# Dst placing in src order with the source's attention scalars carried along, and a reworked last layer

## What was changed

The src read-back becomes a stage of its own ahead of the dst placing. It keeps four words of each edge in src order, and makes the digits of dst and a row number of 16 bits from them. The dst placing then goes over the 104 groups of src slots. Each tile of these belongs to one node tile, so the scalars of its sources are looked up from that tile alone: SP fetches the tile's rows of 8 scalars, VectorE compares the row numbers, TensorE turns the result and multiplies, and ScalarE copies the 8 scalars behind the edge's four words. A scattered row grows from 4 to 12 words (from 2 to 4 in the src placing), and empty src slots are scattered to an upper half of the dst slots that nobody reads. The read-back of the dst slots splits 12 words, on VectorE and ScalarE. Layer 0's lookup stage and the store of its scalars are gone; layer 1's lookup stays. In the last layer ScalarE applies the normalization in one step, VectorE writes the projected rows straight into the sums, so that the reload goes, and the selection matrix is made in eight pieces for a group of eight tiles, as layer 2's was already.

```diff
-        dve.tensor_scalar(self.idx[:, j, :], self.pos[:, :], MIDDLE, None, ALU.add).then_inc(self.s_idx, 1)
+        if self.slot_base is None:
+            dve.tensor_scalar(self.idx[:, j, :], self.pos[:, :], MIDDLE, None, ALU.add).then_inc(self.s_idx, 1)
+        else:
+            dve.tensor_tensor(self.idx[:, j, :], self.pos[:, :], self.slot_base[:, bass.ds(g * U, U)], ALU.add) \
+                .then_inc(self.s_idx, 1)
...
+    def act_stage(self, act, pay, g, j):
         wait(act, self.s_scat[j], quarters(g, j, 16 * U))
-        act.copy(self.stage[:, j, :, :], self.edges.pay[:, bass.ds(g * U, U), self.words]).then_inc(self.s_stage, 1)
-    def pool_body(self, pool, g, j):
+        act.copy(self.stage[:, j, :, 0:4], pay[:, bass.ds(g * U, U), :]).then_inc(self.s_stage, 1)
+    def pool_body(self, pool, g, j, steps=1):
         pool.wait_ge(self.s_idx, g + 1)
-        pool.wait_ge(self.s_stage, g + 1)
...
     def sp_load(self, sp):
-        sp.dma_start(self.back[:, :, :, :].rearrange("r k e w -> r k (e w)"),
-                     self.slots_dram.rearrange("(k r e) w -> r k (e w)", r=SB, e=P)).then_inc(self.s_back, 16)
+        rows = self.slots_dram[0:ST * P, :].rearrange("(k r e) w -> r k (e w)", r=SB, e=P)
+        for part in range(2):
+            sp.dma_start(self.back[:, 4 * part:4 * part + 4, :, :].rearrange("r k e w -> r k (e w)"),
+                         rows[:, 4 * part:4 * part + 4, :]).then_inc(self.s_back[part], 16)
...
+class Resorted:
+    def __init__(self, s):
+        self.pay = s.sb("pay2", [P, ST, 4])
+        self.digits = [s.sb(f"dst_{x}", [P, ST], F16) for x in ("hi", "lo")]
+        self.row16 = s.sb("row16", [P, ST], F16)
+        self.iota_row = s.sb("iota_row", [P, P, 2], F16)
+        self.slot_base = s.sb("slot_base", [P, ST])
+def read_back_first(nc, c, order, slots_dram, again):
     with ExitStack() as ctx:
+        s = Scope(nc, ctx, "back_src")
+        def targets(w, a, b):
+            return [again.pay[:, a:b, w]] + ([order.words[w - 2][:, a:b]] if w >= 2 else [])
+        rb = ReadBack(s, order, 4, slots_dram, targets)
+        digit = s.sb("digit", [P, 2, ST], U32)
+        away = s.sb("away", [P, ST], I32)
+        none = s.sb("none", [P, ST])
+        s_away, s_digit, s_none = s.sem("away"), s.sem("digit"), s.sem("none")
...
+            def _(dve):
+                dve.tensor_copy(again.iota_row[:, :, :], c.iota[:, :].unsqueeze(2).to_broadcast([P, P, 2]))
...
+                rb.dve_all(dve)
+                dve.tensor_scalar(digit[:, 0, :], dst[:, :], LO_BITS, None, ALU.logical_shift_right).then_inc(s_digit, 1)
+                dve.tensor_scalar(digit[:, 1, :], dst[:, :], LO - 1, None, ALU.bitwise_and).then_inc(s_digit, 1)
+                dve.tensor_scalar(none[:, :], order.key[:, :], 0.0, 1024.0, ALU.min, ALU.mult).then_inc(s_none, 1)
+                dve.wait_ge(s_none, 1)
+                dve.wait_ge(s_digit, 1)
+                dve.tensor_tensor(again.digits[0][:, :], none[:, :], digit[:, 0, :], ALU.add).then_inc(s_none, 1)
+                dve.wait_ge(s_away, 2)
...
+class SourceScalars:
...
+        self.nc, self.c, self.order, self.again, self.heads, self.pl = nc, c, order, again, heads, pl
+        self.sel = s.sb("sel", [P, 2, U // 2, P, 2], F16)
+        self.sel_t = s.sb("sel_t", [P, 2, U, P])
+        self.own = s.sb("own", [P, 4, U, heads])
+        self.turned = ps[:, 6, :].bitcast(F16).rearrange("p (u e) -> p u e", u=U)
...
+    def sp_own(self, sp, g, j):
+        wait(sp, self.s_look, g - 3)
+        for q in range(U // PACK):
+            for k, tile in enumerate(tile_registers(self.nc, sp, self.order, g, q)):
+                sp.dma_start(self.own[:, j, q * PACK + k, :],
+                             self.c.att[:, bass.ds(tile, 1), 0:self.heads].squeeze(1)).then_inc(self.s_own[j], 16)
+    def dve_rows(self, dve, g, j):
+        wait(dve, self.s_turned, g - 1)
+        one_hot(dve, (self.again.iota_row,), (self.again.row16,), self.s_row_hot, (self.sel,), g, j % 2)
+    def pe_turn(self, pe, g, j):
+        pe.wait_ge(self.s_row_hot, g + 1)
+        wait(pe, self.s_sel_t, g)
+        hold(pe, self.s_held)
+        for u in range(U):
+            mm = pe.transpose(self.turned[:, u, :], column(self.sel, j % 2, u), self.c.ident16[:, :])
+        mm.then_inc(self.s_turned, 1)
+    def pe_look(self, pe, g, j):
+        pe.wait_ge(self.s_sel_t, g + 1)
+        pe.wait_ge(self.s_own[j], quarters(g, j, 16 * U, 1))
+        wait(pe, self.pl.s_stage, 2 * g)
+        for u in range(U):
+            mm = pe.matmul(self.look[:, u, :], self.sel_t[:, j % 2, u, :], self.own[:, j, u, :], start=True, stop=True)
+        mm.then_inc(self.s_look, 1)
+    def act_turned(self, act, g, j):
+        act.wait_ge(self.s_turned, g + 1)
+        wait(act, self.s_look, g - 1)
+        act.copy(self.sel_t[:, j % 2, :, :], self.turned[:, :, :]).then_inc(self.s_sel_t, 1)
+    def act_stage(self, act, g, j):
+        self.pl.act_stage(act, self.again.pay, g, j)
+        act.wait_ge(self.s_look, g + 1)
+        act.copy(self.pl.stage[:, j, :, 4:4 + self.heads], self.look[:, :, :]).then_inc(self.pl.s_stage, 1)
...
+def place_second(nc, c, edges, again, by_src, heads, slots_dram):
+    with ExitStack() as ctx:
+        s = Scope(nc, ctx, "place1")
+        ps = s.psum("ps", [P, 8, 512])
+        pl = Placing(s, c, edges, 1, again.digits, SG, 4 + heads, slots_dram, ps, again.slot_base)
+        sc = SourceScalars(s, nc, c, by_src, again, heads, pl, ps)
+        with nc.Block() as block:
+            @block.sync
+            def _(sp):
+                groups4(sp, SG, lambda g, j: sc.sp_own(sp, g, j))
+            @block.vector
+            def _(dve):
+                def body(g, j):
+                    pl.dve_body(dve, g, j)
+                    sc.dve_rows(dve, g, j)
+                edge_groups(dve, SG, body)
+                pl.dve_end(dve)
+            @block.tensor
+            def _(pe):
+                def body(g, j):
+                    pl.pe_body(pe, g, j)
+                    sc.pe_turn(pe, g, j)
+                    if started(g, 1):
+                        sc.pe_look(pe, g - 1, (j - 1) % 4)
+                edge_groups(pe, SG, body)
+                pl.pe_end(pe)
+                sc.pe_look(pe, SG - 1, (SG - 1) % 4)
+            @block.scalar
+            def _(act):
+                def body(g, j):
+                    pl.act_body(act, g, j)
+                    if started(g, 1):
+                        sc.act_stage(act, g - 1, (j - 1) % 4)
+                    sc.act_turned(act, g, j)
+                edge_groups(act, SG, body)
+                sc.act_stage(act, SG - 1, (SG - 1) % 4)
+            @block.gpsimd
+            def _(pool):
+                edge_groups(pool, SG, lambda g, j: pl.pool_body(pool, g, j, steps=2))
                 pl.pool_end(pool)
...
+                def store(j, k):
                     sp.wait_ge(s_rows, j + 1)
-                    sp.dma_start(table_dram[bass.ds(j * P, P), :], rows[:, k, :]).then_inc(s_out[k], 16)
+                    sp.dma_start(table_dram[bass.ds(j * P, P), :],
+                                 c.acc[:, bass.ds(j, 1), 0:D].rearrange("p a d -> p (a d)")).then_inc(s_out, 16)
...
+                def turned(j, k):
+                    act.wait_ge(s_tr, j + 1)
+                    wait(act, s_mm, j - 1)
+                    for half in range(2):
+                        act.activation(h_t[:, k, half, :], ps[:, k, half * P:(half + 1) * P], ACT.Identity,
+                                       bias=offset[:, half:half + 1], scale=gain[:, half:half + 1]).then_inc(s_ht, 1)
...
-                def turned(j, k):
-                    dve.wait_ge(s_tr, j + 1)
-                    wait(dve, s_mm, j - 1)
-                    for half in range(2):
-                        ins = dve.tensor_scalar(h_t[:, k, half, :], ps[:, k, half * P:(half + 1) * P],
-                                                cols[:, 2, half:half + 1], gain[:, half:half + 1],
-                                                ALU.subtract, ALU.mult)
-                        ins.then_inc(s_half, 1)
-                    for half in range(2):
-                        dve.wait_ge(s_half, 2 * j + half + 1)
-                        ins = dve.tensor_scalar(h_t[:, k, half, :], h_t[:, k, half, :], cols[:, 1, half:half + 1], None,
-                                                ALU.add)
-                    ins.then_inc(s_ht, 1)
+                dve.tensor_tensor(offset[:, :], cols[:, 2, :], gain[:, :], ALU.mult).then_inc(s_offset, 1)
+                dve.wait_ge(s_offset, 1)
+                dve.tensor_tensor(offset[:, :], cols[:, 1, :], offset[:, :], ALU.subtract).then_inc(s_offset, 1)
...
-                def select(g, j):
-                    wait(dve, s_agg, (g - 1) * U if started(g, 2) else 0)
+                def select(g, j, u):
+                    row = order.row[:, bass.ds(g * U + u, 1)]
                     if norm is None:
```

(177 more changed lines are left out.)

142 lines of the change are left out of this document (67 added, 75 removed).

## What the kernel has to compute

```python
# layer 0 (h = relu(layernorm(x)))
xh = (h @ W).reshape(N, 8, 32)
a_src = einsum('nhd,hd->nh', xh, att_src)        # 8 scalars of each node
a_dst = einsum('nhd,hd->nh', xh, att_dst)
e = leaky_relu(a_src[src] + a_dst[dst], 0.2)     # src, dst with a loop for each node
alpha = exp(e - segment_max(e, dst)[dst]); alpha = alpha / segment_sum(alpha, dst)[dst]
out = segment_sum(xh[src] * alpha[:, :, None], dst) + bias
# layer 3
xb = (h - running_mean) * rsqrt(running_var + BN_EPS) * gamma + beta
g = xb @ weight
out = relu(segment_sum(dinv[src] * dinv[dst] * g[src], dst) + bias)
```

## Where the time went without the edit

| | before |
|---|---|
| time, median of 3 | 9350.78 us (9350.19 to 9351.66) |
| the profiled execution's own time | 9353.75 us |
| span of the profile | 9352.0 us |
| granted TensorE clock, mean | 0.766 |
| busy PE / DVE / ACT / POOL | 6032.2 / 4910.4 / 1983.3 / 5552.7 us |
| DMA | 645.16 MB, 525,294 packets |

### Its profile

The page is one execution under the profiler, slowest core; times in us unless marked ns, Lnnn a source line. Parts: engine busy times, 40 slices in busy tenths (PEclk is TensorE's granted clock), DMA queues, the critical chain, the costliest instruction groups (busy, mean ns, idle before and its releaser), DMA issues. The chain is left out here.

```text
span 9352.0 us, 141516 instructions
## 1 busy us (share of the span) xinstructions
PE 6032.2 (65%) x29487; PEld 4227.5 (45%) x29487; DVE 4910.4 (53%) x11112; ACT 1983.3 (21%) x5020; POOL 5552.7 (59%) x5751
## 2 busy tenths in 40 slices
PE   6566555554662888856718888499975555455553
PEld 5455444442331666635616656344434444344443
DVE  7544343336983666656926666622235555644444
ACT  1123221110012555522115555212110000100000
POOL 3777677776753777723747777300027777277775
PEclk6767666667985888878958888699987767777776
DMA  1000000000002344421004333333333333333334
GB/s 49 1 4 14 17 2 2 2 2 12 7 5 69 106 107 106 107 33 32 4 13 106 104 105 105 75 146 154 149 130 103 104 103 103 85 99 99 99 99 97
DMA packets 525294, 645.16 MB, mean 69 GB/s; under 512 B 356302, under 2 KB 411098, under 8 KB 518554
## 3 DMA queue, kind: packets, MB, share of 16 engines
q0 software_dynamic: 236608, 441.64, 18.3%
q1 hardware_dynamic: 288602, 202.57, 6.8%
HBM read 469.59 MB, written 164.60 MB: 68 GB/s over the span
## 5 line engine op out<-in xcount | busy, mean ns | idle before, releaser
L1626 POOL DMA_INDIRECT sum_rows<-rows,sum_idx x3328 | 3216.4, 966 | 2296.7 <-DMA sum_idx<-c_by_dst_src_rel 986.1
L1697 PE MATMUL sum_ps<-sum_rows,sum_sel 128*128 128x256 f32 x3328 | 1226.2, 548 | 1024.3 <-DMA sum_rows<-rows,sum_idx 1024.3
L1697 PEld LDWEIGHTS sum_ps<-sum_rows,sum_sel 128*128 128x128 f32 x3328 | 940.6, 290 | 1310.2 <-issue 829.5
L1805 PE MATMUL sum_ps<-sum_rows,sum_sel 128*128 128x264 f32 (+1 forms) x3328 | 1255.3, 510 | 309.9 <-DVE layer_acc L1850 286.3
L1673 DVE TENSOR_TENSOR c_acc<-c_acc,sum_ps 128x256 f32 x1664 | 700.4, 421 | 1144.3 <-PE sum_ps L1697 968.8
L1160 POOL DMA_INDIRECT look_ring<-small,look_idx x736 | 714.9, 971 | 529.9 <-DMA look_idx<-c_by_src_dst 282.9
L1805 PEld LDWEIGHTS sum_ps<-sum_rows,sum_sel 128*128 128x128 f32 x3328 | 685.5, 238 | 728.8 <-DVE layer_acc L1850 366.6
L377 POOL DMA_INDIRECT slots_by_src<-place_stage,place_idx x784 | 764.5, 975 | 375.1 <-issue 234.0
L1842 DVE TENSOR_TENSOR sum_rows<-sum_rows 128x256 f32<-128x256 f32 x1664 | 701.1, 422 | 544.0 <-DMA sum_rows<-rows,sum_idx 542.7
L377 POOL DMA_INDIRECT slots_by_dst<-place_stage,place_idx x784 | 755.2, 963 | 252.5 <-issue 231.9
L2099 PE MATMUL proj_ps<-proj_w,proj_h_t 128*128 128x512 f32 x1960 | 851.2, 593 | 0.1
(11 more groups left out here) (317 smaller groups left out, 8636.1 us busy)
## 6 DMA issues: line engine op xcount, KB each, us to landing
rows<-proj_stage SPq DMA_DIRECT2D x49, 2560.0 KB
sum_rows<-rows,sum_idx POOLq DMA_INDIRECT x3328
slots_by_src<-place_stage,place_idx POOLq DMA_INDIRECT x784
slots_by_dst<-place_stage,place_idx POOLq DMA_INDIRECT x784
rows<-proj_rows SPq DMA_DIRECT2D x98, 128.0 KB
look_ring<-small,look_idx POOLq DMA_INDIRECT x736
sum_own<-layer_pair SPq DMA_DIRECT2D x416, 8.0 KB
sum_own<-layer_pair SPq DMA_DIRECT2D x416, 4.0 KB
```

Of the source, the lines that this page charges most:

```text
L1626: pool.indirect_dma_start(rows[:, j % 2, u, 0:D], None, table_dram, bass.IndirectOffsetOnAxis(ap=idx[:, j, u:u + 1], axis=0)).then_inc(s_g ...
L1697: pe.matmul(ps[:, u % BANKS, 0:D], sel[:, j % 2, u, :], rows[:, j % 2, u, :], start=True, stop=True).then_inc(s_agg, 1)
L1805: pe.matmul(ps[:, BANK0 + u % BANKS, 0:W], sel[:, j, u, :], rows[:, j % 2, u, 0:W], start=True, stop=True).then_inc(s_agg, 1)
```

## Timing with the edit

The edit saved 5.5% of the run time.

| | before | after |
|---|---|---|
| time, median | 9351.22 us (4 runs, 9350.19 to 9353.25) | 8841.29 us (4 runs, 8837.92 to 8843.30) |
| ratio | | 0.9454, 95% interval 0.9438 to 0.9470 |
| span of the profile | 9352.0 us | 8836.2 us |
| granted TensorE clock, mean | 0.766 | 0.757 |
| busy PE / DVE / ACT / POOL | 6032.2 / 4910.4 / 1983.3 / 5552.7 us | 6005.6 / 4502.2 / 2099.7 / 5142.5 us |

What follows compares the result with a forecast made beforehand. GpSimd was taken to pace dst placing, and GpSimd and VectorE to bind layer 0's lookup. Gains of 412 us (layer 0), 25 (reload), 8 (projecting), 45 (last sum) and 6 (attention table) sum to 496: 8,855 us, between 8,800 and 8,925.

Steps and rivals of the forecast that it cites:

- the lookup stage of layer 0: Layer 0 lookup, removed: 416 gathers at 1.279 us, about 532 us, running to 2,740.
- The forecast's second half: Dst placing: with the added lookup work, a group's chain of 8.6 us stays behind GpSimd.
- this chain: Dst placing group: 16 small products and two ScalarE copies more make an estimated chain of 8.6 us.
- The way to a slower kernel: Dst placing: lookups join a group's serial chain, over 15 us instead of 10.1; total about 9,380 us; chance of slower 0.02.
- Dst placing itself: Dst placing: from 784 to 832 scatters at the same pace, some 60 us more.
- The src read-back: Ahead of dst placing instead of inside src placing: about 45 us more, judged by the dst one's 35 us.
- The read-back of twelve words: Dst read-back after dst placing: twelve words add about 15 us.
- The attention table: Attention table no longer stored: some 6 us less.
- The reload: Last layer: the reload of 6,272 KB at 332 GB/s and its waits go, about 25 us less.
- The projection: Last layer: projecting gains about 8 us.
- The last sum: Last layer's sum: selection in eight pieces makes it resemble layer 2's, about 45 us less over 832 gathers.

## Afterwards

### Why the prediction was right, and where a size was off

The forecast was 8,855 us, a gain of 496 us; the kernel took 8,841.3 us against 9,351.2, a gain of 510 us. That it came so close is in part luck: stage by stage the forecast missed by 45 us to one side, more than half of it at the src read-back, and by 25 us to the other.

**Main cause: the lookup stage of layer 0, 542 us long, is gone, and the same lookup is now hidden in a stage that GpSimd paces.** The forecast took 532 us for the stage, the time of its gathers. In the profile its whole stretch, 2,203.2 to 2,745.5 us, has no counterpart after; the 10 us more lie ahead of the first gather and behind the last. From the timeline of the kernel before (start, length, engine):

```profile
2205.75 0.98 POOL L1160 DMA_INDIRECT look_ring<-small,look_idx  x1 [23.39 <-DMA look_idx<-c_by_dst_src]
...
2737.44 0.94 POOL L1160 DMA_INDIRECT look_ring<-small,look_idx  x1 [0.30 <-issue]
...
2745.55 0.23 DVE L1382 COPY max_stage<-c_by_dst_dst 128x128 f32<-128x128 f32 x1 [0.87 <-PEq L77]
```

The three stretches that grew, dst placing and the two read-backs, took 114 us of this back.

The forecast's second half, that the lookups stay hidden in dst placing, is shown from two sides. From 1,300 to 2,200 us the profile after names no wait but issue ahead of GpSimd's scatters, while ScalarE waits 5.2 us in each group for buffers of landed scatters. And with half of the scatters left out a group took 8.33 us, with the lookups left out too it took 5.16 us; with all eight scatters it takes 10.26. So the lookups put 3.2 us on a group's chain, 349 us in all by the two stage lengths (899 and 550 us), a lower granted clock included (0.75 against 0.90). All of this fits under the scatters, with 1.9 us a group to spare at a clock of 0.75 and 1.5 us at 0.70, where the chain took 8.8 us. In the kernel after the clock was 0.59 from 1,700 to 2,200 us and the scatters kept their pace; how long the chain is by itself at that clock no run shows. The forecast had put this chain at 8.6 us without a sum for what the lookups add, so that it came so near is in part luck. The way to a slower kernel that it named, a chain of over 15 us a group, did not come about.

**Dst placing itself: forecast 60 us more, measured 72.** 48 more scatters at 1.266 us are 60.8 us, as forecast. The rest is a term that was left out: each scatter grew from 963 to 978 ns, 12.5 us over 832. The timelines show where. VectorE makes one-hot comparisons of two SBUF operands in every group, and a scatter that one of them lengthens ends 0.82 to 0.84 us after it, as here (kernel after):

```profile
1709.03 0.56 DVE L160 TENSOR_TENSOR place_hot_hi<-edges_iota_hi,edges_dst_hi 128x784 f16<-128x784 f16 x1
1709.28 1.15 POOL L388 DMA_INDIRECT slots_by_dst<-place_stage,place_idx  x1 [0.30 <-issue]
```

Of 703 scatters after (1,300 to 2,200 us) 72 took 1.0 us or more, up to 1.29; of 631 before (1,300 to 2,100 us) 41 did, up to 1.07. All of them started inside a comparison. The others took 958 ns on average in both kernels, so the wider rows have no part in it that shows. Of the 72, 16 started inside the third comparison, which is new, and 56 inside the one behind it. That the third shifts the old ones to where a scatter starts is argued and not tried.

**The src read-back: forecast 45 us, measured 21.4. This is the term that was mis-sized.** Its size was taken from the 35 us between the last scatter and the lookup in the kernel before, where the dst slots are read back. That holds 12 us from the last scatter to the next stage's first instruction (2,169.6 to 2,181.5), which the end of src placing had before as well (1,148.5 to 1,161.1). The read-back alone was 21.7 us. The window from 2,170 to 2,180 us, which the forecast read as the wait for the load, lies ahead of the load's issue and moved 0 GB/s. The timeline of the kernel before shows the step (start, length, engine):

```profile
2168.68 0.96 POOL L377 DMA_INDIRECT slots_by_dst<-place_stage,place_idx  x1 [0.30 <-issue]
2181.52 0.33 SPq L767 DMA_DIRECT2D back_dst_back<-slots_by_dst  x1
...
2201.21 1.02 DVE L818 SCALAR_TENSOR_TENSOR c_by_dst_row<-back_dst_tile_f,c_by_dst_dst 128x832 f32<-128x832 f32 x1
```

The read-back of twelve words went the other way, 20.9 us more instead of 15, and TensorE waits twice for the load, 12.8 and 7.2 us in the timeline after, where it waited once, 7.5 us, before.

**The attention table: forecast 6 us less, measured 1.7 in the stretch that ends with the last src scatter.** The store that is gone was issued at 1,118.5 us, 30 us ahead of that scatter, so little could be gained there.

**Last layer.** The reload was worth 21.7 us (forecast 25). The projection gained 16.2 us where 8 were forecast: before, VectorE was the engine that was full, 59.66 of 60 us, at 5 instructions a tile; after, VectorE is down to 3.9 of 10 us, and ScalarE and TensorE are both full at 1.2 us a tile, against 1.5 us.

```profile
8080.00:8140.00 60.00, 53.00 (x237) 37.68 (x236) 59.66 (x199) 23.67 (x40) 0.00 (x0) 1.00 0.26 87
```

(A window of the kernel before; busy time of PE, PEld, DVE, ACT, POOL.) The forecast gave no row for its 8 us. TensorE's 53.00 us for 40 tiles here, 1.33 us each, were not a floor: after, it does a tile in 1.2 us.

**The last sum gained 47.7 us, forecast 45, and for the reason that layer 2's sum, whose selection was already made in eight pieces, pointed to.** (The two groups of gathers that the 45 us were taken from give 49 over 832.) The selection made by one comparison of 1.2 us held up a gather that GpSimd started inside it. The timeline of the kernel before shows one:

```profile
8607.27 0.95 POOL L1626 DMA_INDIRECT sum_rows<-rows,sum_idx  x1 [0.30 <-issue]
...
8607.69 1.22 DVE L1659 TENSOR_TENSOR sum_sel<-c_iota,c_by_dst_row 128x1024 f32<-128x1024 f32 x1
8608.52 1.21 POOL L1626 DMA_INDIRECT sum_rows<-rows,sum_idx  x1 [0.31 <-issue]
8610.03 0.95 POOL L1626 DMA_INDIRECT sum_rows<-rows,sum_idx  x1 [0.30 <-issue]
```

The gather of 8,608.52 starts inside the comparison and ends 0.82 us after it. So do the others: from 8,200 to 9,200 us 69 of 752 gathers took 1.1 to 2.0 us, every one of them started inside a comparison, and they ended 0.80 to 0.83 us after it; the 654 that started outside took 0.96 us at most. With the one comparison put back alone, the gathers' mean rose from 947 to 1014 ns and the last sum from 1,080 to 1,126 us; with eight comparisons of 0.287 us, which like the long one read two operands, they stayed at 951 ns and the kernel at 8,832.7 us. So neither the new edge order nor the sum of the comparisons' time counts, but the length of one. The Trainium skill, "SBUF — State Buffer", section "Summary: rules for kernel authors", says that when VectorE has two SBUF inputs while the GpSimd instruction reads SBUF, the second one to issue is blocked until the first is done. For a gather that comes second the traces agree: after the long comparison with the 0.80 to 0.83 us above, and with the short pieces by little, 45 of 786 gathers at 1.0 to 1.07 us. For a comparison that comes second they do not: the one of 8,607.69 starts inside the gather of 8,607.27 and still takes 1.22 us, and none of the 94 in that 1,000 us took more than 1.30.

**What did not happen:** no other stage paid for the change. From the maxima of layer 0 to the last projection both kernels need 5,318 us. The scattered rows of 48 bytes instead of 16 (958 ns a scatter outside the comparisons in both kernels) and the edges in src order (layer 2's gathers at 948 ns, 949 before) left no trace in the time.

### What to carry to other kernels

A stage that one engine paces by the count of its instructions can take work for the other engines at no cost, up to the length of a group's own chain; look for a neighbouring stage whose work the same loop could do, and measure the room by leaving out part of the pacing engine's work, with TensorE's granted clock beside it. Do not size a new stage from the gap between two others: split the gap at its first instruction, and see which part the place already has. Where GpSimd issues indirect DMAs, cut long comparisons of two SBUF operands on VectorE into short ones.

### What the runs showed of the hardware that was not expected

An indirect DMA for 128 rows costs GpSimd nearly the same whatever the rows' size: 958 ns for rows of 16 and of 48 bytes, 947 for 1,024 bytes, where no comparison holds it up, with 0.3 us of issue before each. One that is lengthened by a comparison of two SBUF operands on VectorE started inside it and ends 0.80 to 0.84 us after it, whether the comparison takes 0.56 or 1.22 us; the comparison of 1.22 us was itself held up by less than 0.1 us. And the chain of a dst placing group that has TensorE in it is not of one length: with half of the scatters left out it took 8.33 us at a granted clock of 0.75 and 8.8 at 0.70. TensorE's granted clock was 0.65 in the window 1250:1650 of the kernel before, 0.74 after, 0.75 with half of the scatters and 0.90 with the lookups left out too, means between its levels of 1.2 GHz (0.5) and 2.4 GHz (1.0).
